# Attention scores on four groups of 32 rows of TensorE, tiles of 128 queries as the unit of work, and the norm's reciprocal root moved into the exponential

**Profile.** How to read it: one execution, slowest core, us unless ns; L and a number is a source line. 1 busy time by engine, 2 the same in 40 slices (tenths; PEclk the granted TensorE clock), 3 DMA queues, 4 the chain that set the end, 5 groups by cost and what they waited for, 6 DMA issues and landing times.

```text
span 91.5 us, 1616 instructions; the slowest of 8 cores (88.0 to 91.5 us)
## 1 busy us (share of the span) xinstructions
PE 76.1 (83%) x554; PEld 57.6 (63%) x554; DVE 59.1 (65%) x171; ACT 45.0 (49%) x124; POOL 29.3 (32%) x66
## 2 busy tenths in 40 slices
PE   5923995838987699999999999996999988999820
PEld 5912542726964387878589667664558667889710
DVE  0335679792759965857468229446899997985451
ACT  6961271864101053534638667664647548376500
POOL 5308886000969600000000000003303563773530
PEclk9997557997599999999999999999999999999996
DMA  1979200026270000000000000000000000000020
GB/s 44 161 245 293 88 0 0 0 102 242 92 252 7 2 9 0 0 4 0 7 7 0 0 4 0 7 0 0 0 0 0 7 0 0 0 0 0 29 61 29
DMA packets 3320, 3.87 MB, mean 42 GB/s; under 512 B 464, under 2 KB 2672, under 8 KB 3312
## 3 DMA queue, kind: packets, MB, share of 16 engines
q1 hardware_dynamic: 3312, 3.77, 14.1%
HBM read 1.90 MB, written 0.26 MB: 24 GB/s over the span
## 4 chain that ended last, share of the span: by engine, by line
PE 65%; DVE 15%; ACT 5%; DMA 5%; issue 4%; POOL 2%; SPq 1%; POOLq 1%; DVEq 0%; ACTq 0%
PE bank_c L938 7%; DMA x_in<-in_x 5%; PE bank_b L880 4%; PE bank_b L886 4%; DVE a_nmax L655 3%; PE bank_a L916 2%; PE bank_a L989 2%; PE bank_a L794 2%; PE bank_d L1003 2%; DVE q_prob L608 2%; PE bank_a L922 2%; PE bank_d L916 2%; PE bank_d L922 2%; PE bank_d L1031 2%; PE bank_a L807 2%
## 5 line engine op out<-in xcount | busy, mean ns | idle before, releaser
L655 DVE TENSOR_REDUCE a_nmax<-bank_b 128x2 f32<-128x512 f32 (+1 forms) x24 | 15.8, 688 | 7.6 <-PE bank_b L888 4.2
L386 POOL TENSOR_SCALAR p_var<-p_mv 128x1 f32<-128x1 f32 x4 | 0.8, 191 | 36.9 <-DVE p_mv L693 36.9
L480 ACT ACTIVATE probs<-bank_a 128x512 f32<-128x512 f32 x12 | 7.2, 598 | 8.0 <-PE bank_a L918 7.0
L381 POOL TENSOR_SCALAR q_block<-strips,strip_sel 128x1024 fp32r<-128x1024 f32 x6 | 7.5, 1260 | 8.3 <-DMA strips<-kq_parts 8.3
L880 PE MATMUL bank_b<-strips,q_block 128*128 128x256 f32 x32 | 7.9, 336 | 0.9 <-DVE a_nmax L655 0.8
L480 ACT ACTIVATE probs<-bank_d 128x512 f32<-128x512 f32 x12 | 7.2, 597 | 2.2 <-PE bank_d L918 1.1
L938 PE MATMUL bank_c<-probs,v_head 128*32 128x128 f32 (+1 forms) x128 | 7.0, 333 | 0.0
L880 PEld LDWEIGHTS bank_b<-strips,q_block 128*128 128x128 f32 x32 | 5.2, 193 | 2.0 <-issue 1.2
L430 ACT ACTIVATE nmaxT<-bank_b 8x256 fp32r<-8x256 f32 (+1 forms) x5 | 1.8, 368 | 8.4 <-PE bank_b L897 8.3
L886 PE MATMUL bank_b<-strips,q_block 128*128 128x128 f32 x32 | 5.2, 285 | 0.4 <-DVE a_nmax L655 0.4
L801 PE MATMUL bank_d<-ones 128*128 128x128 f32 x20 | 4.1, 391 | 1.1 <-DVE ones L556 1.1
(11 more groups left out here) (211 smaller groups left out, 207.0 us busy)
## 6 DMA issues: line engine op xcount, KB each, us to landing
strips<-kq_parts SPq DMA_DIRECT2D x6, 256.0 KB, 2.6
W_sb<-in_W SPq DMA_DIRECT2D x1, 512.0 KB, 6.4
pfKT_sb<-in_pfKT SPq DMA_DIRECT2D x1, 320.0 KB, 6.3
pfV_sb<-in_pfV SPq DMA_DIRECT2D x1, 320.0 KB, 7.1
x_in<-in_x SPq DMA_DIRECT2D x2, 128.0 KB, 3.2
out<-x_out SPq DMA_DIRECT2D x4, 64.0 KB, 1.6
KT_sb<-in_KT SPq DMA_DIRECT2D x1, 192.0 KB, 2.7
V_sb<-in_V SPq DMA_DIRECT2D x1, 192.0 KB, 5.7
```

The lines of the kernel that those rows point to most:

```text
L381: nc.gpsimd.tensor_scalar(s.q_block[:, g], s.strips[:, :, 1, :].bitcast(F32), strip_sel[:, g:g + 1], 1.0, ALU.mult, ALU.mult).then_inc(*s. ...
L480: nc.scalar.activation(dst, col_bank(s, i)[:], ACT.Exp).then_inc(*s.act_col.done(f"exp{i}"))
L655: nc.vector.tensor_reduce(dst, row_bank(s, f"row{i}")[:].rearrange("p (a b) -> p a b", a=heads), axis=AX.X, op=ALU.max, negate=True).then_ ...
```

**Timings so far.**

| what | value |
|---|---|
| time before, median of 3 | 93.89 us (93.80 to 94.73) |
| span of the profiled execution, slowest core | 91.5 us (88.0 to 91.5 us over the cores) |
| TensorE busy in it | 76.1 us (83%), 554 instructions |
| VectorE busy | 59.1 us (65%), 171 |
| ScalarE busy | 45.0 us (49%), 124 |
| GpSimd busy | 29.3 us (32%), 66 |
| mean granted clock, die 0 / die 1 | 0.979 / 0.988 |

**Computes.**

```python
def pattention(x, K, V):
    a = softmax(128 ** -0.5 * einsum('btc,nc->btn', x, K), axis=-1)
    return einsum('btn,nc->btc', a, V)

def attn(x):                      # x: layernorm of the kernel's input
    h = layer_norm(x)
    k, q, v = pattention(h, kK, kV), pattention(h, qK, qV), pattention(h, vK, vV)   # 128 keys each
    o = causal_sdpa(heads(q), heads(k), heads(v))     # 16 heads of 8 channels, 256 x 256 scores
    x = pattention(o, pK, pV) + x                     # 128 keys
    return pattention(layer_norm(x), fK, fV) + x      # 512 keys

def ffn(x):                       # Wq = clip(round(W / (mean|W| + EPS)), -1, 1)
    return relu(x @ Wq1.T + b1) @ Wq2.T + b2          # 128 -> 512 -> 128

x = x + layernorm(attn(layernorm(x)))
x = x + layernorm(ffn(layernorm(x)))
```

**Modification.** Both score directions now read the strips directly: a product takes the 32 partitions of one group of heads as operands, the four groups follow each other for each head j, and q_block with its copies is gone. A unit is one tile of queries against one tile of keys, or against its causal range, for all 16 heads, and it fills four banks. A table (USES) names the PSUM bank of every step, and a step waits for the table's previous user of its bank. The maxima are moved tile by tile. Products of ones with ones (fill, fill_opening) are put between the pieces in TensorE's list, in place of one block of five. In front of the q/k/v attention and of the 512-key attention, the norm only subtracts the mean, and the reciprocal root comes in as the scale of the exponential; it also multiplies the negated maximum (qkv_bias, mix_bias). In the tail, the eps of a norm is a constant third group of its statistics, so that GpSimd has one operation instead of two. Quantising W and x1 move from VectorE to GpSimd, the sums over W from VectorE to ScalarE, clearing A's strips from ScalarE to VectorE, and the load of B's x to ScalarE's queue. All lists have a new order.

```diff
+        ALL = (0, 1, 2, 3)
+        ROW_QUADS = ((0, ALL), (1, ALL[:2]), (1, ALL[2:]))
+        COL_QUADS = ((0, 0), (0, 1), (1, 1))
...
-            s.q_block = own("q_block", [P, G, G, T], F32R)
...
+        USES = [
+                (A, "fill7", (0,)), (A, "fill6", (0,)), (A, "sums", (1,)), (A, "row0", (3, 0, 2, 1)),
+                (A, "row1", (5, 4, 7, 3)), (A, "fill5", (0,)), (A, "max_T0", (2,)), (A, "fill4", (0,)),
...
+        BANK_OF = {(owner, name): at for owner, name, at in USES}
+        def bank_of(s, step, g=0):
+            return BANKS[BANK_OF[s, step][g]]
...
-            def move_max(s, h):
-                sp.wait_ge(*s.act_row.at(f"max_T{h}"))
-                first, last = s.max_parts[h][0], s.max_parts[h][-1]
-                sp.dma_start(s.q_block[MAX_ROW:MAX_ROW + 1, first:last + 1].bitcast(F32), s.nmaxT[h][:].bitcast(F32))\
-                  .then_inc(s.max_moved[h], 16)
+            def move_max(s, t):
+                sp.wait_ge(*s.act_max.at(f"max_T{t}"))
+                sp.dma_start(s.strips[MAX_ROW::STRIP, :, 1, t * P:(t + 1) * P].bitcast(F32), s.nmaxT[t][:].bitcast(F32))\
+                  .then_inc(s.max_moved[t], 16)
...
-            def q_block(s, g):
-                if g == 1:
-                    pool.wait_ge(*pool_prep.at("strip_sel"))
-                    pool.wait_ge(s.stacked, 16 * STACKS)
-                nc.gpsimd.tensor_scalar(s.q_block[:, g], s.strips[:, :, 1, :].bitcast(F32), strip_sel[:, g:g + 1], 1.0,
-                                        ALU.mult, ALU.mult).then_inc(*s.pool_qkv.done(f"block{g}"))
+            def keep_x1(s, t):
+                pool.wait_ge(*s.pool_x1.at("rstd"))
+                nc.gpsimd.tensor_scalar(s.x1[:, t, :], s.x_in[:, t, :], s.q_mv[:, t, 0:1], s.q_rstd[:, 0, t:t + 1],
+                                        ALU.subtract, ALU.mult).then_inc(*s.pool_x1.done(f"x1_{t}"))
+            def quantize(i):
+                pool.wait_ge(*dve_prep.at("nthr"))
+                nc.gpsimd.tensor_scalar(W_neg[:, i, :], W_sb[:, i, :], W_nthr[:, i:i + 1], 1.0, ALU.is_lt, ALU.mult)\
+                    .then_inc(*pool_W.done(f"neg{i + 1}"))
+                nc.gpsimd.tensor_scalar(W_pos[:, i, :], W_sb[:, i, :], W_thr[:, i:i + 1], 1.0, ALU.is_gt, ALU.mult)\
+                    .then_inc(*pool_W.done(f"pos{i + 1}"))
+                pool.wait_ge(*pool_W.at(f"pos{i + 1}"))
+                nc.gpsimd.tensor_tensor(W_q[:, i, :], W_pos[:, i, :], W_neg[:, i, :], ALU.subtract)\
+                    .then_inc(*pool_W.done(f"W{i + 1}"))
...
             def proj_rstd(s, t):
                 pool.wait_ge(*s.dve_tail[t].at("mv"))
-                nc.gpsimd.tensor_scalar(s.p_var[:, t:t + 1], s.p_mv[:, t, 1:2], 1.0, EPS, ALU.mult, ALU.add)\
-                    .then_inc(*s.pool_tail[t].done("var"))
-                pool.wait_ge(*s.pool_tail[t].at("var"))
-                nc.gpsimd.tensor_tensor(s.p_rstd[:, t:t + 1], s.p_var[:, t:t + 1], power[:, 0:1], ALU.pow)\
+                nc.gpsimd.tensor_tensor(s.p_rstd[:, t:t + 1], s.p_mv[:, t, 1:2], power[:, 0:1], ALU.pow)\
...
+            def load_x(s):
+                act.dma_start(s.x_in[:], x[s.n]).then_inc(s.x_loaded, 16)
...
+            def weight_sums():
+                act.wait_ge(W_loaded, 16)
+                for i in range(2):
+                    nc.scalar.activation(W_abs[:, i, :], W_sb[:, i, :], ACT.Abs, accum_out=W_sums[:, i:i + 1])\
+                        .then_inc(*act_sums.done(f"sum{i + 1}"))
...
+            def qkv_exp(s, t, name):
+                act.wait_ge(*s.dve_bias.at(f"bias{t}"))
+                i, done = "qkv".index(name), (s.act_q, s.act_k, s.act_v)["qkv".index(name)].done
+                nc.scalar.activation(s.q_exp[:, t, i, :], (s.b, s.c)[t][:, i * NP:(i + 1) * NP], ACT.Exp,
+                                     bias=s.q_bias[:, t, i:i + 1], scale=s.q_rstd[:, 1, t:t + 1],
+                                     accum_out=s.q_sum[:, t, i:i + 1])\
+                    .then_inc(*done(f"exp{t}"))
...
+            def clear_strips(s):
+                nc.vector.memset(s.strips[:, :, 0, :].bitcast(F32), 1.0).then_inc(*dve_prep.done(f"strips_k{s.n}"))
+                nc.vector.memset(s.strips[:, :, 1, :].bitcast(F32), 0.0).then_inc(*dve_prep.done(f"strips_q{s.n}"))
...
             def qkv_ln(s):
-                dve.wait_ge(*s.pool_qkv.at("rstd2"))
+                dve.wait_ge(*pool_prep.at("eps1"))
                 for t in range(NT):
-                    normalise(s.h_ln[:, t, :], s.x_in[:, t, :], s.q_mv, s.q_rstd[:, 1, :], t)\
-                        .then_inc(*s.dve_qkv.done(f"ln{t}"))
+                    dve.wait_ge(*s.dve_ln.at(f"mv{t}"))
+                    centre(s.h_ln[:, t, :], s.x_in[:, t, :], s.q_mv, t).then_inc(*s.dve_ln.done(f"ln{t}"))
...
+            def qkv_bias(s, t):
+                dve.wait_ge(*s.pool_ln.at("rstd"))
+                dve.wait_ge(*s.dve_nmax.at(f"max{t}"))
+                nc.vector.tensor_scalar(s.q_bias[:, t, :], s.q_nmax[:, t, :], s.q_rstd[:, 1, t:t + 1], None, ALU.mult)\
+                  .then_inc(*s.dve_bias.done(f"bias{t}"))
...
-            def q_block(s):
-                dve.wait_ge(*pool_prep.at("strip_sel"))
-                dve.wait_ge(s.stacked, 16 * STACKS)
-                nc.vector.tensor_scalar(s.q_block[:, 0], s.strips[:, :, 1, :].bitcast(F32), strip_sel[:, 0:1], None,
-                                        ALU.mult).then_inc(*s.dve_qkv.done("block0"))
...
+            def mix_bias(s, t):
+                dve.wait_ge(*s.pool_tail[t].at("rstd"))
+                dve.wait_ge(*s.dve_tail[t].at("mix_max"))
+                nc.vector.tensor_scalar(s.m_bias[:, t:t + 1], s.m_nmax[:, t:t + 1], s.p_rstd[:, t:t + 1], None, ALU.mult)\
+                  .then_inc(*s.dve_tail[t].done("mix_bias"))
...
-            def keep_warm():
-                pe.wait_ge(*B.dve_qkv.at("k_lo"))
-                for _ in range(KEEP_WARM):
-                    mm(B.a[:, 0:P], ones[:], ones[:], start=True, stop=True)
+            def fill_opening(s):
+                mm(s.d[:, T:T + P], ones[:], ones[:], start=True, stop=True)
+            def fill(name, times):
+                await_bank(A, name)
+                for _ in range(times):
+                    mm(bank_of(A, name)[:, 0:P], ones[:], ones[:], start=True, stop=True)
...
-            def row(s, i):
-                g, kind = divmod(i, 3)
-                if i == 0:
-                    pe.wait_ge(*pool_prep.at("row_mask"))
-                    pe.wait_ge(*s.dve_qkv.at("block0"))
-                elif kind == 0:
-                    pe.wait_ge(*s.pool_qkv.at(f"block{g}"))
-                await_row_bank(s, f"row{i}")
-                q, k, dst = s.q_block[:, g], s.strips[:, :, 0, :], row_bank(s, f"row{i}")
-                if kind < 2:
-                    for n in range(2):
-                        j = 2 * kind + n
-                        mm(dst[:, n * T:(n + 1) * T], q[:, j, P:T], k[:, j, :],
-                           start=n == 0, stop=False, skip_group_check=True)
-                    mm(dst[:].rearrange("p (a b) -> p a b", a=2)[:, :, P:T], ident_bf[:], row_mask[:, 0:2, :],
-                       start=False, stop=True, skip_group_check=True).then_inc(*s.pe_row.done(f"row{i}"))
...
+            def row(s, u):
+                t, js = ROW_QUADS[u]
+                pe.wait_ge(s.stacked, 16 * STACKS)
+                keys = (t + 1) * P
+                for n, j in enumerate(js):
+                    for g in range(G):
+                        if n == 0:
+                            await_bank(s, f"row{u}", g)
+                        strip = s.strips[STRIP * g:STRIP * (g + 1), j]
+                        mm(bank_of(s, f"row{u}", g)[:, n * keys:(n + 1) * keys], strip[:, 1, t * P:(t + 1) * P],
+                           strip[:, 0, 0:keys], start=n == 0, stop=False, skip_group_check=True)
+                pe.wait_ge(*pool_prep.at("row_mask"))
+                for g in range(G):
+                    heads = bank_of(s, f"row{u}", g)[:].rearrange("p (a b) -> p a b", a=len(js))
+                    mm(heads[:, :, t * P:keys], ident_bf[:], row_mask[:, 0:len(js), :],
+                       start=False, stop=True, skip_group_check=True).then_inc(*s.pe_row.done(f"row{u}_{g}"))
...
+            def col(s, u):
+                keys, t = COL_QUADS[u]
+                pe.wait_ge(s.max_moved[t], 16)
+                for j in range(G):
+                    for g in range(G):
+                        if j == 0:
+                            await_bank(s, f"col{u}", g)
+                        strip = s.strips[STRIP * g:STRIP * (g + 1), j]
+                        last = mm(bank_of(s, f"col{u}", g)[:, j * P:(j + 1) * P], strip[:, 0, keys * P:(keys + 1) * P],
+                                  strip[:, 1, t * P:(t + 1) * P], start=j == 0, stop=keys < t and j == G - 1,
+                                  skip_group_check=True)
+                        if keys < t and j == G - 1:
```

(102 more changed lines are left out.)

603 lines of the change are left out of this document (285 added, 318 removed).

**Predicted.** It took TensorE to bound the kernel from 31 us until the last tile leaves, and a chain of small steps at clock 0.72 before that. 93.9 - 3 - 6 + 3 + 0.5 - 1 = 87.4, say 87.5 us, between 82.5 and 94.

**After the run.** New time over old: 0.806, so faster.

The changed kernel takes 75.98 us (median, 75.91 to 76.00) against 93.85 us; the ratio is 0.806 (95% interval 0.803 to 0.810), 17.9 us less. The span of the slowest core fell from 91.5 to 74.2 us, and the cores now lie between 73.5 and 74.2 us. Some executions of these kernels, the one before included, come out several per cent longer with cores of a die at a granted clock near 0.8 (one of the four with full rows in experiment 1 took 91.87 us, the others 84.4 to 84.5), and no difference is read from them.

What follows compares the result with a forecast made beforehand.

Steps and rivals of the forecast that it cites:

- the score products: In the scores of both sequences: 160 products on four overlapping row groups cost 8 us instead of 14, a gain of 6 us.
- the value products: In the attention: 192 instructions instead of 128, at 49 ns each, cost 3 us more.
- the order of the tiles: Whole tiles go one by one, A's tail fills waits of B's scores, the last part has fewer gaps: 1 us gained.
- the clock: Before the scores: TensorE's steps were read at a clock of 0.72, with no term in the sum.
- the fillers: Between the pieces in TensorE's list: they sit mostly in waits and cost 0.5 us.
- The opening: Before the scores: steps leave the critical path, sequence A's memsets and the bias take some back; 3 us gained.
- a GpSimd root: In the opening, before the first transposes: it comes off the critical path, 0.71 us.
- the block of dummy products: In the opening, on TensorE: five dummy products come off the critical path, 1.78 us.
- the masked copy of the queries: At the end of the opening's chain: it comes off the critical path, 1.35 us.
- gave back 1 to 2 us: In the opening: two memsets of sequence A's strips, now VectorE's, take back 1 to 2 us; the bias adds a little.
- The slower rival: In score and value products: row groups do not overlap, about 97 us; slower by over 1% had chance 0.13.

Runs made afterwards that it cites:

- experiment 1: The changed kernel with every score product taking all 128 partitions of the strips instead of its group's 32, q scaled down by 10,000: 84.44 us.

**Why the prediction was wrong.**

The forecast was 87.5 us with a range of 82.5 to 94; the kernel takes 75.98 us. The direction was right, and so was the mechanism that it named, TensorE's score products overlapping on four groups of rows. Three terms were sized wrong (the score products, the value products, the order of the tiles), and one, the clock, was put at nothing.

**The main cause: TensorE has less to do in the scores.** With the same kernel and full 128-row score products it took 84.44 us, so that the four row groups working side by side are worth 8.5 of the 17.9 us. The forecast took 49 ns a score product from the value products, 8 us for 160; the trace shows four of 128 columns every 0.11 us, 28 ns each, and 55 ns at 256 columns, which is 128 x 0.028 + 32 x 0.055 = 5.3 us instead of 14 before.

**The value products cost nothing more.** They were to add 3 us, being 192 instructions instead of 128 at a fixed 49 ns. They come at 30 ns: 64 of them take 1.89 us. Of the instructions of before half had 256 columns and half 128, all of now have 128, and the step took a price per instruction for what goes with the columns.

Together the forecast gave scores and value products a gain of 3 us. By the spacings it is 8.7 us of TensorE in the scores and nothing lost in the value products; the run with full rows puts the score products alone at 8.5 us of the time.

**The clock was not in the sum at all.** The forecast read the granted clock of 0.72 before the scores and made no term of it. In the trace before, a core whose clock stayed at 1.00 ended at 88.0 us and the slowest, at 0.935, at 91.5 us: 3.5 us of the metric, of which up to 0.7 us is its later input (the transfer of x took 4.37 us on it and 3.67 us on the other). After the change all cores have 0.998 or more. The forecast put the fillers, the products of ones between the pieces, down as a cost of 0.5 us. Without them the changed kernel takes 86.58 us, 10.6 us more: TensorE then has more waits, its clock falls to between 0.58 and 0.75 from 10 to 20 us, by core, and stands at 0.81 later on, on the slowest core after 0.50 to 0.60 until 42 us. In another execution without them a core with a mean clock of 0.953 ended at 75.4 us, little later than with them (73.3 to 74.2 us), so that nearly all of the 10.6 us is clock. The fillers are what lets the other parts count.

**The opening gave back 6.6 us, not 3, but most of it is the clock.** The first score product starts at 18.8 us instead of 25.5 us. Of these, 3.8 us lie between two cores of the trace before (21.7 us at full clock, 25.5 us at the lower one) and are, but for 0.3 us, the 3.5 us above, input included; the other 2.8 us are near the 3 us forecast, by luck. The forecast took off a GpSimd root (0.71 us), the block of dummy products (1.78 us) and the masked copy of the queries (1.35 us), and gave back 1 to 2 us, which leaves 1.8 to 2.8 us and not 3. And the copy that it read in the chain is sequence B's, at 28.8 us, behind the first score product; A's own ran beside the dummy products. What each of the steps brought by itself was not tried.

**The order of tiles was put at 1 us.** The slowest core's span fell by 17.3 us. By rounding, 3.5 (clock) + 2.8 (opening at a full clock) + 10.9 (from there to the end: 88.0 - 21.7 = 66.3 us against 74.2 - 18.8 = 55.4 us) come to 17.2. Row groups take 8.5 us of the last term, and some 2.4 us are left for order, banks and smaller steps, against 1 us forecast. The same 10.9 us split by place show what the order did. From the last copy of the attention's output to the end it took 29.6 us and now 25.1 us, 4.5 us less, and the row groups have no part in that, as it was 25.1 us with full rows too. The attention ahead of it went from 36.7 to 30.3 us, only 6.4 us less, since it now holds the first pieces of A's tail; with full rows it took 38.8 us.

What an early tail is worth depends on the list that it is compared with. With all tail pieces moved behind B's attention, the changed kernel took 92.38 us, 16.4 us more, though B's attention ended at the same 49 us. Part of that is the clock, which fell to 0.50, and part a list that was not made for a late tail: its last part took 41.2 us, where the kernel before needed 29.6 us. With the clock held at 1.00 by further fillers, at least 8 us remained. Against the kernel before it is the 4.5 us.

**The slower rival did not come about, but it exists.** It had the row groups not overlap, at 97 us (its own terms, 2, 3 and 2 us more with most of the opening given back, come nearer to 100). Something worse happens when units hold one group only: the kernel before with 32-row products in its old units took 131.57 us. Two products of 256 columns then take 0.72 us instead of 0.24 us, and the granted clock stood at 0.50 for 65 us although TensorE was busy throughout. The masks on 128 rows between them went from 0.12 to 0.32 us, nearly as many times as long, so that it may be the turns between 32 and 128 rows that cost, and not only one group queueing. Either way the change of the unit, all four groups for one tile of queries, is not a side matter of the row groups: in the old units they did not gain.

**What the prices do not do is add up.** Taken away one at a time from the new kernel, row groups cost 8.5, fillers 10.6 and the early tail 16.4 us, together twice the gain. Without the fillers and without the early tail TensorE's clock fell as well (to 0.81 and to 0.50), so these two prices hold clock that the kernel before had mostly kept; with full rows it stayed at 1.00. The 8.5 us are thus the only one of the three that is free of it.

Put together, the forecast net gain was 6.5 us and the measured one 17.9. Of the 11.4 us between them 5.5 are the score and value products, 3.5 the clock, 1.4 the order, 0.5 the fillers that cost nothing; the rest is rounding and what lies outside of the span.

The Trainium skill, "TensorEngine Tiling (Array Packing)", section Theoretical Speedup, gives up to four times where the small dimension, here the contraction, is 32 or less. The trace agrees for 128 columns: 28 ns against 111 ns in the run with full rows; at 256 columns it is 55 against 120 ns there. The Trainium skill, "TensorE: Matmul & The Clock Gate", section The mechanism, says that weight loads overlap with products in flight only across row groups. The traces agree in part. With 32 rows in the old units the pair of products on one group took three times its former 0.24 us at half the clock, more than the clock alone explains. But in the kernel before, products of 256 columns on all 128 rows came 0.12 us apart although the profile gives each weight load 0.19 us, so there the loads did overlap on the same rows.

**What to carry to other kernels.**

Contractions of 32 rows on TensorE should be issued so that all four row groups have work between any two 128-row instructions; their order inside that stretch did not matter (76.12 us group by group, 75.98 us head by head). When TensorE gets less to do, look at its granted clock in the forecast: waits that were filled by work become waits in which the clock falls, and products of ones in waits that exist anyway were worth 10.6 us here, while on the chain they cost 0.22 us each. Begin the serial tail of the first tiles under the wide stage of the last ones: the last part shrank from 29.6 to 25.1 us.

**What the runs showed of the hardware.**

- Sixteen 32-row products listed group by group run on all four groups at once: the first of each group starts within 0.05 us of the others.
- TensorE without rest, but with one row group at a time between masks on 128 rows, was granted 0.50 of its clock for 65 us, and the untouched masks themselves went from 0.12 to 0.32 us. Why was not shown.
- In the profiled execution without fillers the granted clock was 0.81 on seven cores from 26 us and on the eighth from 42 us to the end; with them it was 1.00 in every stretch. Why it was 0.81 was not shown.
- Fewer instructions do not mean less time on TensorE, nor more of them more: 674 took 66.9 us of busy time where 554 had taken 76.1 us.
